# Gated cross-attention block, one core: four expert products held back into the drain of a matmul-bound kernel

## The edit

All four expert products of the second last batch leave the slots of the last batch. The first is put at the head of the drain, the second behind the weighted values of unit 62; the other two stay after the drain. `z` gets four buffers in place of two, so that all four tiles live until then, and the waits of the z split on earlier products go. The drain's banks are dealt out anew (`LATE_BANK`), with a wait in front of each reuse; the last weighted values go to the usual bank, and the transposes of unit 63 come right behind those of unit 62. The VectorE results of the two moved products are put into its drain, the first between the subtraction and the sum of the last softmax.

```diff
-        zt_hi = sb("zt_hi", [P, 2, DC, P], F32R)
-        zt_lo = sb("zt_lo", [P, 2, DC, P], F32R)
+        zt_hi = sb("zt_hi", [P, TT, DC, P], F32R)
+        zt_lo = sb("zt_lo", [P, TT, DC, P], F32R)
...
-        LATE_FF = (2, 3)
+        LATE_FF = (0, 1, 2, 3)
+        LATE_BANK = (4, 7, 6, 7)
...
-            return CROSS if last_unit(b, u, 2) else VALUE
+            return VALUE
...
             def drain(u):                       # TensorE
                 g = B * NU + u
                 if u == 0:
-                    out_ready(B, u)
-                    project(B, u, range(TT))
-                if unit_back(B, u, 2)[0]:
-                    when(pe, s_prob, g - 1)
-                    when(pe, s_o_lo, g - 2)
-                    if last_unit(B, u, 2):
-                        pe.wait_ge(s_masked, 2 * NU * B)
+                    pe.wait_ge(s_masked, 2 * NU * B)
+                    feed_forward(B - 1, 0, LATE_BANK[0])
+                if u == 1:
+                    pe.wait_ge(s_o_lo, g - 2)
+                    weigh_values(B, u)
+                out_ready(B, u)
+                project(B, u, range(TT))
+                if u == 0:
+                    pe.wait_ge(s_prob, g - 1)
                     for i in range(2 * TT):
-                        if i == TT and u == 0:
+                        if i == TT:
                             pe.wait_ge(s_zt_lo, TT * (B - 1))
-                        turn_prob(B, u, i)
-                if u == 0:
+                        turn_prob(B, 0, i)
+                    pe.wait_ge(s_prob, g)
+                    pe.wait_ge(s_res, TT * (B - 2) + 1)
+                    for i in range(2 * TT):
+                        turn_prob(B, 1, i)
                     weigh_values(B, u)
-                if u == 1:
-                    out_ready(B, u)
-                    project(B, u, [0, 1])
-                    weigh_values(B, u)
-                    project(B, u, [2, 3])
-                if u == 2:
-                    out_ready(B, u)
-                    project(B, u, range(TT))
+                    feed_forward(B - 1, 1, LATE_BANK[1])
...
-            for t in LATE_FF:
-                feed_forward(B - 1, t, WORK - 1 + t)
+            for t in (2, 3):
+                if t == 3:
+                    pe.wait_ge(s_res, TT * (B - 2) + 2)
+                feed_forward(B - 1, t, LATE_BANK[t])
...
             def drain(u):                       # VectorE
...
+                    result(B - 1, 0, LATE_BANK[0], xin)
                     total(B, u)
...
+                    attended_lo(B, u)
+                    result(B - 1, 1, LATE_BANK[1], xin)
```

More of the change, by code:

```diff
@@ L589, in feed_forward @@
                 when(pe, s_zt_lo, TT * (b - 1) + t + 1)
-                i = t % 2
-                three(ps[:, bank, :], [(zt_hi[:, i, c, :], zt_lo[:, i, c, :], wf_hi[:, c, :], wf_lo[:, c, :])
+                three(ps[:, bank, :], [(zt_hi[:, t, c, :], zt_lo[:, t, c, :], wf_hi[:, c, :], wf_lo[:, c, :])
                                        for c in range(DC)], True, True).then_inc(s_f_mm, 1)
@@ L813, in z_hi @@
                 when(act, s_zt_mm, TT * (b - 1) + t + 1)
-                if t >= 2 or isinstance(b, int) and b == B:
-                    when(act, s_f_mm, TT * (b - 1) + t - 1)
-                act.activation(zt_hi[:, t % 2, :, :], ps[:, bank, :].rearrange("p (c n) -> p c n", c=DC),
+                act.activation(zt_hi[:, t, :, :], ps[:, bank, :].rearrange("p (c n) -> p c n", c=DC),
                                ACT.Copy).then_inc(s_zt_hi, 1)
@@ L1039, in z_lo @@
                 when(dve, s_zt_hi, TT * (b - 1) + t + 1)
-                dve.tensor_tensor(zt_lo[:, t % 2, :, :], ps[:, bank, :].rearrange("p (c n) -> p c n", c=DC),
-                                  zt_hi[:, t % 2, :, :].bitcast(F32), ALU.subtract).then_inc(s_zt_lo, 1)
+                dve.tensor_tensor(zt_lo[:, t, :, :], ps[:, bank, :].rearrange("p (c n) -> p c n", c=DC),
+                                  zt_hi[:, t, :, :].bitcast(F32), ALU.subtract).then_inc(s_zt_lo, 1)
             def result(b, t, bank, to=row):
@@ L1117, in drain @@
                 g = B * NU + u
-                if unit_back(B, u, 1)[0]:
+                if u == 0:
                     dve.wait_ge(s_top_ok, g)
@@ L1144, in _ @@
                 if t:
-                    result(B - 1, t, WORK - 1 + t, xin)
+                    result(B - 1, t, LATE_BANK[t], xin)
                 y_variance(B, [t])
@@ L1148, in _ @@
                     dve.wait_ge(s_res_in, 16 * B)
-                else:
-                    dve.wait_ge(s_res, TT * (B - 2) + t + 1)
+                dve.wait_ge(s_res, TT * (B - 2) + t + 1)
                 y_gain(B, t, ps[:, t, :])
@@ L1153, in _ @@
                     z_lo(B, 0, SCORE)
-                    result(B - 1, n, WORK - 1 + n, xin)
+                    result(B - 1, n, LATE_BANK[n], xin)
                 y_variance(B, [n])
                 x1(B, t, B + t)
-                if t:
-                    dve.wait_ge(s_res, TT * (B - 2) + n + 1)
+                dve.wait_ge(s_res, TT * (B - 2) + n + 1)
                 y_gain(B, n, ps[:, n, :])
```

## The program it belongs to

```python
def xattn(x, context, mask):                    # one layer
    x = layer_norm(x, g_norm)
    q, (k, v) = x @ Wq, split(context @ Wkv)    # 512->1024, 384->2*1024
    k, v = concat(null_k, k), concat(null_v, v) # 78 keys
    sim = where(mask, (q * s) @ (k * s).T, -big)
    out = softmax(sim) @ v @ Wout               # 1024->512
    return layer_norm(out, g_out)

x = x + tanh(g_xattn) * xattn(layernorm(x), context, mask)
idx = argmax(log_softmax(logits) + gumbel(u))   # one expert of 8, chosen once
x = x + tanh(g_ffn) * (layernorm(x) @ W[idx] + b[idx])
```

## The kernel as it stood

| | |
|---|---|
| time, median of 3 runs (us) | 736.42 (735.84 to 737.39) |
| profiled execution: time, span (us) | 735.95, 734.2 |
| busy in the span: TensorE, VectorE, ScalarE, GpSimd | 98%, 66%, 40%, 34% |
| TensorE's share of the chain that ended last | 91% |
| granted TensorE clock, whole span | 0.998 |

### One profiled run, no edit

How to read it: one execution, slowest core, us unless ns; L and a number is a source line. 1 busy time by engine, 2 the same in 40 slices (tenths; PEclk the granted TensorE clock), 3 DMA queues, 4 the chain that set the end, 5 groups by cost and what they waited for, 6 DMA issues and landing times.

```text
span 734.2 us, 11800 instructions
## 1 busy us (share of the span) xinstructions
PE 721.2 (98%) x4214; PEld 548.8 (75%) x4214; DVE 483.7 (66%) x923; ACT 293.2 (40%) x491; POOL 249.0 (34%) x247
## 2 busy tenths in 40 slices
PE   8999999999999999999999999999999999999886
PEld 7977777777777777777777777777777777777565
DVE  4945757686567766676657766676757774476664
ACT  7533443543353423543344333542425332443421
POOL 2113324343333333243432433343333332243223
PEclk9999999999999999999999999999999999999999
DMA  7964311100121003100131003100120003000101
GB/s 225 329 205 124 110 52 67 53 23 9 67 96 38 9 1 123 51 23 9 51 109 37 9 0 123 51 23 9 51 80 9 0 9 116 17 1 29 58 21 66
DMA packets 29253, 45.59 MB, mean 62 GB/s; under 512 B 10641, under 2 KB 10657, under 8 KB 29225
## 3 DMA queue, kind: packets, MB, share of 16 engines
q1 hardware_dynamic: 28933, 44.87, 18.3%
q0 software_dynamic: 288, 0.35, 0.3%
q10 hardware_dynamic: 4, 0.00, 0.0%
HBM read 31.77 MB, written 13.43 MB: 62 GB/s over the span
## 4 chain that ended last, share of the span: by engine, by line
PE 91%; DVE 4%; DMA 3%; issue 1%; ACT 1%; SPq 0%; POOL 0%; DVEq 0%; ACTq 0%
PE ps L503 21%; PE ps L505 20%; PE ps L504 20%; PE ps L566 9%; PE ps L607 9%; PE ps L573 8%; PE ps L579 2%; PE ps L509 2%; DMA stage<-in_L_xattn_Wkv 2%; DMA xin<-in_x 1%; DMA stage<-in_L_xattn_Wq 1%; DVE row L1013 1%; DVE row L1006 0%; DVE y_stat L1135 0%; DVE x_stat L909 0%
## 5 line engine op out<-in xcount | busy, mean ns | idle before, releaser
L1051 DVE TENSOR_TENSOR prob<-ps,mask_bias 128x312 f32<-128x312 f32 x128 | 55.8, 478 | 145.1 <-PE ps L566 145.1
L1228 POOL TENSOR_TENSOR prob<-prob,s_top 128x624 f32<-128x624 f32 x63 | 77.6, 1231 | 208.4 <-DVE s_top L1104 207.9
L837 ACT ACTIVATE o_hi<-ps 128x512 fp32r<-128x512 f32 x64 | 38.2, 598 | 219.7 <-PE ps L607 219.7
L503 PE MATMUL ps<-xt_hi,wq_hi 128*128 (+1 forms) x256 | 105.6, 413 | 0.2 <-DVE xt_lo L925 0.2
L503 PE MATMUL ps<-wo_hi,o_hi 128*128 128x512 f32 x256 | 104.3, 407 | 0.9 <-DVE o_lo L1066 0.9
L505 PE MATMUL ps<-wo_lo,o_hi 128*128 128x512 f32 x256 | 101.1, 395 | 0.0
L504 PE MATMUL ps<-wo_hi,o_lo 128*128 128x512 f32 x256 | 101.0, 394 | 0.0
L505 PE MATMUL ps<-xt_lo,wq_hi 128*128 (+1 forms) x256 | 100.3, 392 | 0.0
L504 PE MATMUL ps<-xt_hi,wq_lo 128*128 (+1 forms) x256 | 100.0, 390 | 0.0
L1239 POOL TENSOR_TENSOR prob<-prob,s_rcp 128x624 f32<-128x624 f32 x63 | 81.7, 1297 | 34.7 <-DVE s_rcp L1061 34.7
L566 PEld LDWEIGHTS ps<-k_sb,q_sb 64*128 64x128 f32 x1024 | 62.1, 187 | 23.3 <-issue 23.3
(11 more groups left out here) (113 smaller groups left out, 1204.6 us busy)
## 6 DMA issues: line engine op xcount, KB each, us to landing
xin<-in_x SPq DMA_DIRECT2D x32, 256.0 KB, 3.0
x_res<-in_x SPq DMA_DIRECT2D x8, 1024.0 KB, 5.1
out<-row SPq DMA_DIRECT2D x30, 256.0 KB, 2.4
stage<-in_L_xattn_Wkv SPq DMA_DIRECT2D x6, 512.0 KB, 6.2
k_dram<-k_st SPq DMA_DIRECT2D x8, 308.0 KB, 5.5
k_sb<-k_dram SPq DMA_DIRECT2D x16, 154.0 KB, 2.7
v_sb<-v_dram SPq DMA_DIRECT2D x16, 154.0 KB
stage<-in_L_xattn_Wq SPq DMA_DIRECT2D x4, 512.0 KB, 6.6
```

The costliest lines, as they stand in the source:

```text
L503: pe.matmul(out_ap, a_hi, b_hi, start=(first and n == 0), stop=False)
L1051: dve.tensor_tensor(prob[:, u % 2, TT * e:TT * (e + 1), :], psum_scores(e), mask_bias[:, bass.ds(b, 1), :].to_broadcast([P, TT, JN]), ALU. ...
L1228: pool.tensor_tensor(prob[:, i, :, :], prob[:, i, :, :], spread(s_top[:]), ALU.subtract)\
```

## Forecast, written ahead of the run

The prediction took TensorE to set the pace in the final batch's last slots, with 3.22 us of waits in the drain, up to 3.7 start to start. It summed 736.4 less 3.5 to 732.9 us, between 731.3 and 734.7.

## Measured

The edit saved 0.63% of the run time.

The changed kernel takes 731.21 us (730.73 to 732.23, seven runs) against 735.84 us (734.02 to 737.64, seven runs): ratio 0.9937, 95% interval 0.992 to 0.9953. That is 4.63 us less; 3.5 us were predicted, and the time lies 0.09 us under the lower end of the range.

A forecast was written before the change was run, and what follows sets the result against it.

The forecast's parts named there:

- The main cause: In the drain: two expert products taken from full slots fill TensorE's waits, so its end comes about 3.2 us earlier.
- The sum of the waits: TensorE's waits in the drain: 3.22 us together, up to 3.7 us from start to start; 3.5 us was taken off.
- three bracketed waits: TensorE in the drain: 0.90 us for attended values' low part, 0.79 for turned probabilities, 1.53 until the next transposes may start.
- the two slots without products: Last slots of the final batch: losing two products starts the drain some 5.4 us earlier; the drain grows about 2.2 us.
- a slot without a product: Last slots of the final batch: TensorE takes 9.32 us without idle time; VectorE, at 7.64 us, can follow.
- the first product's result ahead of the last softmax sum: On VectorE in the drain: its delay was expected to vanish behind the projection.
- Behind the drain nothing is taken away or added: After the drain: the two remaining products stay, and the last batch's normalisation chain simply starts earlier; no change in work.
- matmuls 0.42 us apart in the tail: Tail pace after idle, about 0.2 us extra each; over 24 more matmuls loses 4.8 us, giving 737.7; slower had chance 0.05.
- the starting point: Whole kernel before the change: 736.4 us, from which 3.5 us was subtracted.

## Afterwards

### Why the direction and the mechanism were right, and the size was short

- **The main cause was forecast.** Of the 4.63 us about 3.6 are TensorE's waits in the drain, now covered by two expert products that had stood in full slots (a slot is TensorE's work on one eighth of a batch). From the first matmul of slot 5 to the first normalisation statistics of the last batch the kernel took 47.15 us before and 43.52 after, at full clock in both. With both products back in their slots, and all else of the change kept, the kernel took 737.19 us, no faster than before. With one product alone at the head of the drain that way was 45.21 us, with one alone behind the weighted values of unit 62 it was 44.94 us. Covering the same waits with matmuls whose products nobody reads left the way of the kernel before at 47.15 us: the waits have to be covered by work that would otherwise stand in the path.
- **The sum of the waits was right.** The prediction added three bracketed waits of 0.90, 0.79 and 1.53 us to 3.22 and allowed 3.7 from start to start; it took 3.5. The traces show 3.63: the two slots without products became 5.58 us shorter (5.4 were forecast) and the drain 1.97 us longer (2.2). That the sum came out so close is in part luck. The prediction credited the new order of the drain with nothing, and about 0.5 us of the 3.63 is the order's, estimated from the kernel with both products in their old slots, with its stretch of half clock (granted 0.50 instead of 1.00) in the drain taken out. Against that estimate the product at the head of the drain gave 1.41 us and the second one 1.68.
- **VectorE kept up.** The prediction held that a slot without a product would stay bound by TensorE, and that the first product's result ahead of the last softmax sum would not be felt. The slots ran at 9.06 us without idle time on TensorE, and the sixteen last transposes ran through in 1.91 us.
- **The step that failed: "Behind the drain nothing is taken away or added".** The work there is the same, but not the clock at which it runs. The prediction saw matmuls 0.42 us apart in the tail and used them only as a way to lose time, as if the 0.2 us that each lost were a fixed part of the kernel. They were half clock (granted 0.50, that is 1.2 of 2.4 GHz) behind a stretch in which TensorE was busy for 1.27 of 3 us; the profiled execution of after had none, and its tail, from the first statistics of the last batch to the last result, took 25.22 us instead of 26.74, 1.52 us less. The sum had put this term at nothing.
- **What the missing term measures.** With useless matmuls in the waits of its drain and in two idle stretches of its tail, and its path as long as ever (47.13 us from slot 5 to the first statistics), the kernel before took 734.3 us instead of 735.73: that is 1.4 us at the median (0.2 to 2.0 us by the interval), and in the profile drain and tail ran at full clock. The changed kernel with its tail filled as well took 730.56 us, 3.74 us less than that, and the fastest executions, 734.02 us before and 730.36 after, lie 3.66 us apart: the size of the waits. So the gain is 3.6 to 3.7 us of waits, and about 1 us more in the medians. In the two profiles the tail's clock gives 1.52 us, and a later arrival of after at slot 5 takes back 0.43.
- **Where the rest of the miss lies.** The forecast of 732.9 us was 1.69 us above the 731.21 measured. Of this 0.56 us is the starting point: the sum began at 736.4, the median of three executions, and seven executions of the same kernel had a median of 735.84. The waits were 0.13 us larger than forecast, and the remaining 1.0 us goes with the clock, as far as the runs show. The gain's interval, 3.5 to 5.9 us, holds the waits alone too, though a second series of both kernels gave 4.63 us again (736.42 to 731.79).
- **What stays open.** In ten profiled executions of the kernels compared here, the half clock fell in the drain in two of the five whose drain has waits and in none of the five whose drain has none; it fell in the tail in four of the seven whose tail has its idle stretches and in none of the three in which useless matmuls filled them. So a drain without idle time explains part of that 1 us. Whether the changed kernel's tail, whose idle stretches are the old ones, is hit less often than before, or the executions compared only happened so, was not settled. With its drain alone filled by useless matmuls, the kernel before still had the half clock in its tail (26.77 us). A second series of the changed kernel had a median of 731.79 us, but its profile shows a tail at full clock (25.22 us); it has the half clock in the loading of the weights, where it is not shown to cost time, and a later start of the slots, whose cause is open. The Trainium skill (TensorE: Matmul & The Clock Gate, section "What's actually happening") says that the stretch of time over which the chip judges activity is free-running and does not restart with a kernel. That would fit executions of one kernel that differ by over 4 us (734.18 to 738.53 us in 31 executions of the kernel before); no run here shows it directly. The same section of the Trainium skill knows only two states of the clock, 1.2 and 2.4 GHz, and the traces agree: inside a drop the granted clock is 0.50, else 1.00, with mixed windows only at the edges.

### What to carry to other kernels

Work that is needed late but is ready early, and that stands in a stretch without idle time, can be held back into the waits of a drain; its worth is the sum of the waits that it covers, start to start, and it could be read here from the trace of the kernel before within 0.2 us (3.5 forecast, 3.63 measured, of which an estimated 0.5 came from the new order of the drain and not from the products). Look besides at the granted clock in the windows behind every idle stretch of TensorE: filling such a stretch can also buy back a half clock there, so put that in the range as a gain as well as a loss, and take it from several executions, because one profile shows only one draw. Take the starting point of the sum from several executions too: here a median of three stood 0.56 us above one of seven.

### What was not expected of the hardware

- The half clock does not always sit where the trace of one execution shows it. With the tail's idle stretches filled, the profile of the kernel before showed it in the drain, from 697 to 705 us, where it cost 49.93 - 47.15 = 2.8 us; with the new order but without the products in the drain it came there from 701 us on, behind a wait of 1.81 us, and once more in the tail of the same execution; and in one execution of the changed kernel it came at 9 to 13 us, behind a wait of 1.93 us. There, in the loading of the weights, no cost is shown: three other profiled executions with the half clock at 8 to 12 us reached slot 5 at 657.21 to 657.44 us, six without it at 656.97 to 657.87.
- Matmuls whose products nobody reads made a kernel faster: eight in the tail and thirteen in the drain took the kernel before from 735.73 to 734.3 us (ratio 0.9985, 0.9973 to 0.9997), with a path just as long (47.13 us against 47.15) and, in the profile, full clock in drain and tail.
